# The expert rows of a mixture layer in 71 blocks given out by a table, instead of 40 fixed tiles

**Trace summary.** The page is one execution under the profiler, slowest core; times in us unless marked ns, Lnnn a source line. Parts: engine busy times, 40 slices in busy tenths (PEclk is TensorE's granted clock), DMA queues, the critical chain, the costliest instruction groups (busy, mean ns, idle before and its releaser), DMA issues. The chain is left out here.

```text
span 955.7 us, 16201 instructions
## 1 busy us (share of the span) xinstructions
PE 778.2 (81%) x4687; PEld 580.3 (61%) x4687; DVE 617.3 (65%) x2346; ACT 345.0 (36%) x711; POOL 600.0 (63%) x869
## 2 busy tenths in 40 slices
PE   3889989989899898889888621999999999999500
PEld 1456777657766775667567621677777777777400
DVE  1888998898989989888988623343344333443156
ACT  2433444543453345334532220433333433343100
POOL 5334668887787778778877666155555555555544
PEclk9989999999999899999998655899999999999855
DMA  5894000000000000000000001232222322221098
GB/s 139 333 416 154 1 10 21 18 15 18 20 18 15 17 18 20 12 21 15 24 13 21 24 23 59 79 88 71 83 70 78 82 82 85 79 68 54 27 271 256
DMA packets 75509, 69.69 MB, mean 73 GB/s; under 512 B 8878, under 2 KB 67105, under 8 KB 74418
## 3 DMA queue, kind: packets, MB, share of 16 engines
q1 hardware_dynamic: 57778, 47.69, 15.7%
q0 software_dynamic: 9216, 17.07, 5.5%
q10 hardware_dynamic: 8448, 4.20, 1.5%
HBM read 28.48 MB, written 42.53 MB: 74 GB/s over the span
## 5 line engine op out<-in xcount | busy, mean ns | idle before, releaser
L505 POOL DMA_INDIRECT back<-yo,dest x160 | 156.3, 977 | 59.3 <-issue 59.3
L633 ACT ACTIVATE hid<-bank,b_now 128x512 f32<-128x512 f32 x160 | 109.8, 687 | 178.9 <-PE bank L840 178.4
L848 PEld LDWEIGHTS bank<-w2s,hid 128*128 128x128 f32 x1280 | 149.1, 192 | 18.7 <-issue 18.7
L492 POOL DMA_INDIRECT sent<-pay,slot x128 | 133.7, 1045 | 36.1 <-issue 34.6
L736 PE MATMUL scores<-R,K 128*128 128x128 f32 x896 | 138.4, 303 | 18.1 <-issue 10.8
L736 PEld LDWEIGHTS scores<-R,K 128*128 128x128 f32 x896 | 124.4, 211 | 45.3 <-issue 31.4
L848 PE MATMUL bank<-w2s,hid 128*128 128x128 f32 x1280 | 149.2, 275 | 0.0
L840 PE MATMUL bank<-gotT,w1s 128*128 128x512 f32 x320 | 146.2, 600 | 0.1
L1116 DVE TENSOR_TENSOR yo<-bank,b_rep 128x512 f32<-128x512 f32 x40 | 27.7, 692 | 174.9 <-PE bank L848 169.5
L449 POOL TENSOR_TENSOR K<-K,total 128x256 f32<-128x256 f32 x96 | 73.8, 769 | 59.1 <-PE scores L736 58.9
L995 DVE TENSOR_TENSOR R<-R,total 64x256 f32<-64x256 f32 x192 | 86.9, 453 | 20.6 <-PE scores L736 19.0
(11 more groups left out here) (185 smaller groups left out, 1444.8 us busy)
## 6 DMA issues: line engine op xcount, KB each, us to landing
sent<-hid SPq DMA_DIRECT2D x8, 1320.0 KB, 18.8
got<-sent SPq DMA_DIRECT2D x40, 264.0 KB, 2.8
back<-hid SPq DMA_DIRECT2D x8, 1024.0 KB, 19.8
hid<-back SPq DMA_DIRECT2D x32, 256.0 KB, 4.7
x_all<-in_attn_query_dram SPq DMA_DIRECT2D x16, 256.0 KB, 2.6
out_dram<-x_all ACTq DMA_DIRECT2D x16, 256.0 KB, 4.7
back<-yo,dest POOLq DMA_INDIRECT x160
w1s<-in_ffn_w_dram SPq DMA_DIRECT2D x8, 256.0 KB, 2.8
```

The lines of the kernel that those rows point to most:

```text
L492: g.indirect_dma_start(out=sent[:, :], out_offset=bass.IndirectOffsetOnAxis(ap=slot[:, q, k:k + 1], axis=0), in_=pay[:, q, k // TOPK, :], ...
L505: g.indirect_dma_start(out=back[:, :], out_offset=bass.IndirectOffsetOnAxis(ap=dest[:, i % FT, j:j + 1], axis=0), in_=yo[:, q, j, :], in_o ...
L633: a.activation(hid[:, i % 2, f, :], bank[f][:, :], ACT.Gelu_apprx_tanh, bias=b1_now[:, half, f:f + 1]).then_inc(S["gelu_ready"], 1)
L848: last = m.matmul(bank[4 + q][:, j * C:(j + 1) * C], hid[:, q, f, j * P:(j + 1) * P], w2s[:, buf, f, :], start=(f == 0), stop=(f == FB - 1))
```

**Timings so far.**

| | before |
|---|---|
| median of 3 executions | 952.36 us (952.08 to 958.47) |
| profiled execution, its time | 957.42 us |
| its span | 955.7 us |
| TensorE busy over the span | 778.2 us (81%) |
| 0 to 570 us, attention and routing: TensorE busy | 473.66 us |
| 570 to 597 us, between the stages: TensorE busy, granted clock | 4.31 us, 0.50 |
| 597 to 893 us, experts: TensorE busy, granted clock, DMA share | 295.91 us, 0.99, 0.27 |
| 893 to 956 us, return and store: TensorE busy, granted clock, DMA share | 4.30 us, 0.55, 0.70 |
| GpSimd `back<-yo,dest`, 160 indirect DMAs: mean | 977 ns |
| ScalarE gelu, 128x512, 160 times: mean | 687 ns |
| rows of a tile, 264 KB, issue to landing | 2.8 us |
| w1 of an expert, 256 KB, issue to landing | 2.8 us |
| highest DMA rate of a slice of 24 us (the fills near the start) | 416 GB/s |

**Reference program.**

```python
TOP_K, CAP_FACTOR = 2, 1.25            # D = 128, F = 512, E = 8
logits = x @ wr.T
vals, idx = jax.lax.top_k(logits, TOP_K)
...
cap = max(8, int(max(1, T * TOP_K // E) * CAP_FACTOR))     # 2560
pos = jnp.cumsum(mask.astype(jnp.int32), axis=0) - 1
keep = mask & (pos < cap)
...
xg = x_pad[dispatch]                                       # (E, cap, D)
h = _gelu(jnp.einsum('ecd,edf->ecf', xg, w1) + b1[:, None, :])
y = jnp.einsum('ecf,efd->ecd', h, w2) + b2[:, None, :]
wy = y * g[..., None]
out = jax.ops.segment_sum(wy.reshape(-1, D), dispatch.reshape(-1), num_segments=T + 1)[:T]
```

**Modification.** An expert's rows are cut into blocks of 256, only as many as its count (at most 2560) needs; there are at most 16384/256 + 7 = 71, and 71 are always run. After routing, VectorE makes from the counts a table of the expert and first row of every block (blocks past the last read a region of `sent` with no rows). SyncE reads both values of a block from it into registers (`value_load`). The host lays w1, w2, b1 and b2 of an expert into one array of 128 x 1156 words, 592 KB, and each block loads it anew into a ring of four; rows have a ring of four as well. The ahead-of-time work on b1 and b2 in the prologue goes. TensorE now works on three blocks at once: it turns n, multiplies n-1 by w1 and n-2 by w2. The diff, cut to its core (most removed lines left out):

```diff
+def block_steps(eng, blocks, body):
+    for n in range(4):
+        body(n, n, 0)
+    with eng.Fori(1, blocks // 4) as g:
+        for i in range(4):
+            body(4 * g + i, i, g)
+    for n in range(blocks // 4 * 4, blocks):
+        body(n, n % 4, n // 4)
...
     CAP = max(8, int(max(1, TOK * TOPK // E) * 1.25))
     FB = F // P
-    FT = CAP // TILE
-    PAIR = 2 * FT
+    BLK = 256
+    BJ = BLK // P
+    BLOCKS = TOK * TOPK // BLK + E - 1
+    W2_AT, B1_AT, B2_AT = F, 2 * F, 2 * F + FB
...
-        w1s = sb("w1s", [P, 2, F])
-        w2s = sb("w2s", [P, 2, FB, C])
-        got = sb("got", [P, 2, SUB, ROW])
+        wts = sb("wts", [P, 4, WROW])
+        got = sb("got", [P, 4, BJ, ROW])
         gotT = sb("gotT", [P, 2, TILE])
         hid = sb("hid", [P, 2, FB, TILE])
...
+        def outs_before(n, i, g):
+            return 16 * BJ * (2 * g + i // 2)
...
+            def expert_of_block(n):
+                return sp.value_load(expert_at[0:1, bass.ds(n, 1)], min_val=0, max_val=E - 1)
+            def row_of_block(n):
+                return sp.value_load(row_at[0:1, bass.ds(n, 1)], min_val=0, max_val=E * CAP)
+            def load_weights(e, i):
+                sp.dma_start(wts[:, i, :], ffn_w[bass.ds(e, 1), :, :].rearrange("a p r -> (a p) r")).then_inc(w_in[i], 16)
+            def load_rows(row, i):
+                sp.dma_start(got[:, i, :, :], sent[bass.ds(row, BLK), :].rearrange("(p j) r -> p j r", j=BJ)).then_inc(got_in[i], 16)
+            sp.wait_ge(S["table_ready"], 1)
             sp.wait_ge(S["rows_mm"], B)
...
+            for n in range(4):
+                load_weights(expert_of_block(n), n)
             for p in range(2):
                 sp.wait_ge(scat[p], 16 * SUB * TOPK * TILES // 2)
...
+            for n in range(2):
+                load_rows(row_of_block(n), n)
+            def loads(n, i, g):
+                more_rows = not (isinstance(n, int) and n + 2 >= BLOCKS)
+                more_weights = not (isinstance(n, int) and n < 4)
+                row = row_of_block(n + 2) if more_rows else None
+                e = expert_of_block(n) if more_weights else None
+                if more_rows:
+                    until(sp, S["gotT_ready"], n - 1)
+                    until(sp, S["meta_ready"], n - 1)
+                    load_rows(row, (i + 2) % 4)
+                if more_weights:
+                    sp.wait_ge(S["yo_step"], n - 3)
+                    load_weights(e, i)
+            block_steps(sp, BLOCKS, loads)
...
+            def send_back(n, i, g_):
+                pool.wait_ge(S["yo_ready"], n + 1)
+                until(pool, S["send_step"], n)
                 take_wait(pool, 1).then_inc(S["send_step"], 1)
...
+                for j in range(BJ):
+                    g.indirect_dma_start(out=back[:, :], out_offset=bass.IndirectOffsetOnAxis(ap=dest[:, i, j:j + 1], axis=0),
+                                         in_=yo[:, i % 2, j, :], in_offset=None,
+                                         bounds_check=TOPK * TOK - 1, oob_is_err=False).then_inc(outs[i % 2], 16)
...
+            def gelu(n, i, g):
+                for h in range(2):
+                    act.wait_ge(S["up_ready"], 2 * n + h + 1)
+                    if h == 0:
                         until(act, S["down_ready"], n - 1)
...
+                    for f in range(2 * h, 2 * h + 2):
+                        a.activation(hid[:, i % 2, f, 0:BLK], bank[2 * (i % 2) + h][:, (f % 2) * BLK:(f % 2 + 1) * BLK], ACT.Gelu_apprx_tanh,
+                                     bias=wts[:, i, B1_AT + f:B1_AT + f + 1]).then_inc(S["gelu_ready"], 1)
...
+            pe.wait_ge(S["table_step"], 1)
+            m.matmul(B2[:, 0:E], ones[:, :], counts[:, :], start=True, stop=True).then_inc(S["counted"], 1)
+            def rows_in(n, i, g):
+                pe.wait_ge(got_in[i], 16 * (g + 1))
                 until(pe, S["gotT_sb"], n - 1)
...
+                for j in range(BJ):
+                    last = m.transpose(scores[i % 2][:, j * P:(j + 1) * P], got[:, i, j, 0:C], ident[:, :])
+                last.then_inc(S["gotT_ready"], 1)
+            def up(n, i, g):
                 pe.wait_ge(S["gotT_sb"], n + 1)
...
+                pe.wait_ge(w_in[i], 16 * (g + 1))
+                for h in range(2):
+                    until(pe, S["gelu_ready"], FB * (n - 2) + 2 * h + 2)
+                    for f in range(2 * h, 2 * h + 2):
+                        last = m.matmul(bank[2 * (i % 2) + h][:, (f % 2) * BLK:(f % 2 + 1) * BLK], wts[:, i, f * P:(f + 1) * P], gotT[:, i % 2, 0:BLK],
+                                        start=True, stop=True)
+                    last.then_inc(S["up_ready"], 1)
+            def down(n, i, g):
                 pe.wait_ge(S["gelu_ready"], FB * (n + 1))
                 until(pe, S["yo_ready"], n - 1)
...
+                for j in range(BJ):
                     for f in range(FB):
...
+                        last = m.matmul(bank[4 + i % 2][:, j * C:(j + 1) * C], hid[:, i % 2, f, j * P:(j + 1) * P],
+                                        wts[:, i, W2_AT + f * C:W2_AT + (f + 1) * C], start=(f == 0), stop=(f == FB - 1))
                 last.then_inc(S["down_ready"], 1)
...
+            def work(n, i, g):
+                if not (isinstance(n, int) and not 1 <= n <= BLOCKS):
+                    up(n - 1, (i - 1) % 4, g if i > 0 else g - 1)
+                if not (isinstance(n, int) and not 2 <= n <= BLOCKS + 1):
+                    down(n - 2, (i - 2) % 4, g if i > 1 else g - 1)
+            def experts(n, i, g):
+                rows_in(n, i, g)
+                work(n, i, g)
+            block_steps(pe, BLOCKS, experts)
+            for n in range(BLOCKS, BLOCKS + 2):
+                work(n, n % 4, n // 4)
...
+            def block_table():
+                ts = S["table_step"]
+                v.tensor_copy(counts[:, :], so_far[:, :]).then_inc(ts, 1)
+                dve.wait_ge(S["counted"], 1)
+                v.tensor_scalar(count_i[:, :], B2[:, 0:E], float(CAP), float(BLK - 1), ALU.min, ALU.add).then_inc(ts, 1)
+                dve.wait_ge(ts, 2)
+                v.tensor_scalar(count_i[:, :], count_i[:, :], 8, None, ALU.logical_shift_right).then_inc(ts, 1)
+                dve.wait_ge(ts, 3)
+                v.tensor_copy(cum[:, 0, E:2 * E], count_i[:, :]).then_inc(ts, 1)
+                dve.wait_ge(ts, 4)
+                for k in range(3):
+                    v.tensor_tensor(cum[:, k + 1, E:2 * E], cum[:, k, E:2 * E], cum[:, k, E - 2 ** k:2 * E - 2 ** k], ALU.add).then_inc(ts, 1)
+                    dve.wait_ge(ts, 5 + k)
+                v.tensor_scalar(unused[:, :], cum[:, 0, E:2 * E], -float(BLK), float(CAP), ALU.mult, ALU.add)
+                v.tensor_tensor(behind[:, :, :], cum[:, 3, E:2 * E].unsqueeze(1).to_broadcast([P, NBT, E]),
+                                block_no[:, :].unsqueeze(2).to_broadcast([P, NBT, E]), ALU.is_le).then_inc(ts, 1)
+                dve.wait_ge(ts, 8)
+                v.tensor_reduce(expert_of[:, :], behind[:, :, :], AX.X, ALU.add)
+                v.tensor_tensor(skipped[:, :, :], behind[:, :, :], unused[:, :].unsqueeze(1).to_broadcast([P, NBT, E]), ALU.mult).then_inc(ts, 1)
+                dve.wait_ge(ts, 9)
+                v.tensor_reduce(row_of[:, :], skipped[:, :, :], AX.X, ALU.add).then_inc(ts, 1)
+                dve.wait_ge(ts, 10)
+                v.tensor_scalar(expert_of[:, :], expert_of[:, :], float(E - 1), None, ALU.min)
+                v.scalar_tensor_tensor(out=row_of[:, :], in0=block_no[:, :], scalar=float(BLK), in1=row_of[:, :], op0=ALU.mult, op1=ALU.add).then_inc(ts, 1)
+                dve.wait_ge(ts, 11)
+                v.tensor_copy(expert_at[:, :], expert_of[:, :])
+                v.tensor_scalar(row_at[:, :], row_of[:, :], float(E * CAP), None, ALU.min).then_inc(S["table_ready"], 1)
+                dve.wait_ge(S["table_ready"], 1)
+            block_table()
             fix_gate(GB_R, 4)
...
+            def weigh(n, i, g):
+                q = i % 2
                 dve.wait_ge(S["meta_ready"], n + 1)
                 dve.wait_ge(S["down_ready"], n + 1)
...
+                until(dve, outs[q], outs_before(n, i, g))
+                v.tensor_tensor(yo[:, q, 0:BJ, :], bank[4 + q][:, 0:BLK].rearrange("p (j c) -> p j c", c=C),
+                                wts[:, i, B2_AT:B2_AT + C].unsqueeze(1).to_broadcast([P, BJ, C]), ALU.add).then_inc(S["yo_step"], 1)
                 dve.wait_ge(S["yo_step"], n + 1)
...
+                for j in range(BJ):
+                    last = v.tensor_scalar(yo[:, q, j, :], yo[:, q, j, :], gate[:, i, j:j + 1], None, ALU.mult)
                 last.then_inc(S["yo_ready"], 1)
...
+            def experts(n, i, g):
+                q = i % 2
                 dve.wait_ge(S["gotT_ready"], n + 1)
...
+                until(dve, S["up_ready"], 2 * (n - 1))
+                v.tensor_copy(gotT[:, q, 0:BLK], scores[q][:, 0:BLK]).then_inc(S["gotT_sb"], 1)
```

(138 more changed lines are left out.)

49 lines of the change are left out of this document (8 added, 41 removed).

**Predicted.** The prediction took TensorE, 100% busy in the expert stage, as the bound: 952.4 us, less 33.5 for fewer rows and 2.5 at the end, plus 5 for table, weight loads and waits, gives 921 us, between 909 and 948.

**Effect.** Change in run time: -2.8%.

The changed kernel takes 926.07 us, median of 5 executions, against 952.08 us; the ratio is 0.9723 (95% interval 0.9692 to 0.9753). The single executions were 923.53, 925.14, 926.07, 933.17 and 959.57 us.

The account below looks back on a forecast made before the run.

Parts of the forecast that it names:

- fewer rows at an unchanged pace: Expert stage: 71 blocks do 18,176 rows instead of 20,480 at 14.5 ns a row, 33.5 us less.
- the sum: Whole kernel: 952.4 - 33.5 - 2.5 + 5 = 921 us.
- A block was to take 3.72 us: TensorE in the expert stage: same matmuls with half the rows, so half of a tile's 7.44 us.
- 33.5 us were to be saved: Expert stage: 71 x 3.72 = 264.1 us against 40 x 7.44 = 297.6 us.
- Extra waits of 71 blocks: Expert stage: waits added by running 71 blocks, perhaps 2 us.
- The table and the weight loads ahead of the first rows: Before the first rows: short VectorE steps and four 592 KB loads, mostly hidden in TensorE's 18.1 us wait; 3 us charged.
- The end was to be 2.5 us sooner: Kernel's end: the last block is half as long, so its gating and writes end about 2.5 us sooner.
- The DMA share was to be near 0.65: Expert stage: 592 KB a block adds 1.4 us at 416 GB/s to some 1 us; share before 0.29.
- the other engines should keep up: Expert stage: GpSimd needs 2.8 us of a 3.72 us block, VectorE about 2.3 us, so both have room.
- The ring of four gives two blocks for the load: Weight loads in the expert stage: the ring leaves each load two blocks of time.
- the rival that I had named: Expert stage: weight traffic hampers rows and writes, 4.4 us a block, 48 us more, 969 us; slower by over 1% 0.12.
- Its other form: Expert stage: SyncE's in-order chain paces blocks at 4.4 us instead of 3.72, 969 us; slower by over 1% 0.12.

**Why the prediction was nearly right.**

I forecast 921 us from fewer rows at an unchanged pace, and measured was 926.07 us, in the range of 909 to 948. That it came within 5 us is in part luck: the sum was some 6 to 8 us too high, and a slow rhythm that it left out added about 11 us (926.07 - 915.26). The same kernel timed once more had a median of 943.03 us, and two of its four executions lay above 948. The main cause of the gain is as forecast: TensorE does 18,176 rows instead of 20,480, at 3.73 us for 256 of them. With eight empty blocks added, and the kernel freed of its slow rhythm, it took 947.14 us, 0.995 of before; with 71 blocks and the same freedom 915.26 us, 0.9603. So 31.9 of the 38.1 us between 915.26 us and the 953.36 us of the kernel before go with the eight blocks.

- A block was to take 3.72 us, half of a tile's 7.44. It takes 3.73, wherever nothing holds TensorE up.
- 33.5 us were to be saved in the expert stage. With the rhythm gone the stage took 267.6 us instead of 301.3, 33.7 less. The changed kernel itself took 287.0 us in the execution profiled, only 14.3 less.
- Extra waits of 71 blocks were charged with 2 us. They cost nothing: TensorE was busy 160.00 of 160 us.
- The table and the weight loads ahead of the first rows were charged with 3 us. From the last routing matmul to the first turned rows it took 21.5 us instead of 18.3, so 3.2 us.
- The end was to be 2.5 us sooner. From the last product to the last write's issue it took 5.0 instead of 9.0 us, and another 2.3 us were saved in the return of the rows, which I can't explain; 6.3 us in all.
- The b1 and b2 work dropped at the start, 2.4 us, was not in the sum.
- The DMA share was to be near 0.65, with 1.4 us for a block's 592 KB. It was 0.73 at the sound pace and 0.32 with only the biases loaded, so I estimate 0.41 x 3.73 = 1.5 us for the 524 KB between them, 1.7 us for 592 KB.

So the sum by its terms should have been about 913 us (921 - 2 - 3.8 - 2.4, and 0.2 for the start of the stage), and the kernel without the rhythm takes 915.26. Had nothing else come, 921 would have been 6 us too high.

The step that failed is "the other engines should keep up". For VectorE I set busy time against the block, about 2.3 of 3.72 us, and found room enough. As busy time that was right: it was 90.65 of 160 us, 2.1 us a block. But its stream also holds a wait for the landing of the writes of the block four steps back, since the gated rows kept a ring of two while a block became half as long. A wait in an in-order stream is not busy time, and it counts in full for everything behind it, here the copy of turned rows that TensorE needs. The wait was harmless while the writes landed 1.5 to 2.2 us after their issue, as in most sound steps, and it held TensorE up once they took about 4 us; such landings came only with the full weight traffic. "The ring of four gives two blocks for the load" was true: TensorE waited only 0.4 us for weights late in the stage; I looked at what the load has to meet, not at what it delays.

What came was the rival that I had named, weight traffic hampering rows and writes at 4.4 us a block, but only for a part of the stage: 19 steps of 4.61 us in the profiled execution, worth 16.8 us. Its other form, that SyncE's in-order chain of two reads, two issues and two waits paces the stage, did not come: with the deeper rings the same chain kept up with 3.73 us a block to the end. The slow steps are the main cause by which the kernel stayed short of 915 us, and of its scatter. Two changes independent of each other show it. Rings of four for the gated rows and eight for the row numbers, with all traffic kept, gave 915.26 us (913.76 to 920.03); the old rings with only 68 of 592 KB loaded for a block gave 915.00 us (914.16 to 918.87). In both, TensorE stays 100% busy at 3.73 us a block. Without either, executions of the same kernel took from 918.22 to 971.20 us. Unrolling the loops by eight alone left the scatter, 919.99 to 961.39 us. The clock is not the cause: with the changed kernel run again, the slow steps came at a granted clock of 1.00.

Shown in the trace, but not tried by itself, is how the rhythm keeps going: VectorE gates two blocks at once, so that SyncE issues two weight loads and GpSimd four writes at once, so that the writes land late. Whether the two loads close together or the four writes in a row weigh more, no run parts. What starts it stays open. In the profiled execution of the changed kernel the first step was a landing of 4.0 us while blocks were still gated one at a time and weight loads were still 3.7 us apart; why those two writes were late no run shows. It set in at 713 us in one execution, about 780 us in another and 830 us in a third, and the short waits before it grow: 0.3 to 0.8 us from 622 to 682 us, mostly 0.8 to 1.5 us from 686 to 765 us, in the profiled execution of the changed kernel. A landing of 3.0 us at 709 us was made good again; the one of 4.0 us at 770 us was not.

**What to carry to other kernels.**

When the unit of work is halved, every ring that is waited on for a landing covers half the time it did; go through the rings one by one, those that carry results out as well as those that bring operands in. An added load must be checked for whose landing it delays, and such a wait is looked for in the stream of every engine, for busy shares don't show it. This kernel's executions scattered by over 5% where its predecessor's agreed within 1%, and the reason was a wait close to its limit; a second profile and one run with deeper rings showed which.

**What the runs showed of the hardware.**

- One stage has two steady rhythms with the same code and data: 3.73 us a block and 4.5 to 4.6 us a block, at a granted clock of 1.00 and of 0.98 to 1.00, and it may pass from one to the other in the middle. The slow one moves fewer bytes (181 against 229 GB/s), in bursts with pauses between.
- With the deeper rings the DMA engines held 228 GB/s at a share of 0.74 to 0.75 until late in the stage, beside a fully busy TensorE.
- A write with indexes of 128 rows costs GpSimd the same with and without weight traffic (983 ns in the changed kernel, 982 ns with only the biases loaded); it is the landing that can come later, up to 5.1 us after the issue with 592 KB of weights a block, at most 2.5 us with 68 KB.
